# A decoder stack on eight cores: latent scores on four row tiles, work moved into waits, a power mean by logarithms, and more zero matmuls

## The chip, the cores and the metric

The kernel runs on one Trainium2 chip, the same program on 8 cores, each with one sequence of the batch. The cores don't talk to each other. The metric is the device time of the slowest core in microseconds. Each core has five engines with instruction queues of their own, which run in order and meet only at semaphores: PE (TensorE: matmuls into the accumulator banks, psum), DVE (VectorE), ACT (ScalarE), POOL (GpSimd) and SP, which issues the transfers.

## The reference

The input x is 8 sequences of 128 rows of 128 numbers, with a context of the same shape. Twelve blocks follow each other, each adding to x a function of its layer norm:

```
x = x + _L0_attn_ref(_layernorm(x, axis=-1), ...)              # latent attention, causal
x = x + _L0_xattn_ref(_layernorm(x, axis=-1), ctx_1024, ...)   # cross attention, 16 heads of 8
x = x + _L0_ffn_ref(...)
x = x + _L1_attn_ref(...)                                      # phase memory
x = x + _L1_xattn_ref(_layernorm(x, axis=-1), ctx_1024, ...)
x = x + _L1_ffn_ref(...)
x = x + _L2_attn_ref(...)                                      # recurrence over 128 steps
x = x + _L2_xattn_ref(_layernorm(x, axis=-1), ctx_1024, ...)   # attention under a power mean
x = x + _L2_ffn_ref(...)                                       # eight experts, two chosen
x = x + _L3_attn_ref(...)                                      # sparse mask
x = x + _L3_xattn_ref(...)
x = x + _L3_ffn_ref(...)
```

The power mean of `_L2_xattn_ref` ends in

```
attn = jnp.einsum('bqvh,bvha->bqha', attn_weights, v).reshape(b, q_len, hd)
gem = jnp.exp((z_max + jnp.log(attn)) / p) - shift
return gem @ Wout.T
```

## The kernel before

Each block is a stage (L0a, L0x, L0f, L1a, L1x, L1f, L2a, L2x, L2f, L3a, L3x, L3f), written out once for each engine; the order of an engine's instructions is the order in which `programs` are run through, and nothing reorders it. A stage begins with a layer norm (`ln_vector`, `ln_scalar`, `ln_tensor`): DVE takes statistics of the last stage's sum in psum, ACT makes the factor, DVE `normed`, PE turns it (L239), DVE copies it out. While PE has nothing to do, `fill` (L227) issues matmuls of zeros into a bank that is free; how many at each place is in the table FILLS. `start_sum` (L245, L247) puts the residual and the biases of the stage's result into its sum.

Six stages are attention. Five of them (L0a, L0x, L1x, L2x, L3a; not L3x) work by key: the 16 heads are 4 rounds g of 4 slots j, and a head's numbers lie in rows 32g to 32g+31. PE makes the scores with queries along partitions (L740 in L0a, L274 and L277 elsewhere), DVE takes the lowest of each row (L461, L465), POOL (and DVE for the last round) splits it into two bf16 parts (L449, L451). PE makes the scores once more, turned (L429), and takes the lowest off by matmuls with a negated identity (`shift`, L400); ACT exponentiates (L442); PE sums the exponentials by head (L406) and weighs the values (L416). DVE takes the reciprocal of the sums (L470) and multiplies (L473), and an output matmul follows (L770 in L0a, L870 in L0x, L1x and L3a, L866 in L2x). L2x has a tail, `gem`: Ln (L1432) and Exp (L1435) on ACT ahead of L866. L2f then begins with biases of the experts from 3 rows (L1545).

L0a first makes q and k (L697, L698), the bias of the values (L700, which waits for v_heads of DVE, and L718), four products with the head weights (L713: q_lat, q_swap, k_lat, k_swap), the turned context (L721), a map (L724) and `parts` (L726); masks are added by matmuls (L262, L265). The joined weights (L751) are made between the scores of rounds 0, 1 and rounds 2, 3. DVE turns q and k (L627, L632), sums the biases, and makes q_map (L643); POOL adds up k (L684).

Weights come in packs by one queue of SP (L1620 and on): x, C, L0, V0, context, rows, then X0, L1, X1, L2, L3, M2.

## Time and profile before

| | |
|---|---|
| time, median of 3 runs | 234.99 us (234.92 to 235.5) |
| profiled execution: time | 234.68 us |
| profiled execution: span of its slowest core (core 6) | 232.8 us |
| spans of the eight cores | 222.2 to 232.8 us |
| busy on core 6: PE, DVE, ACT, POOL | 90%, 48%, 34%, 13% |

A span runs from a core's first to its last instruction. PE's busy time holds the matmuls of zeros: those of L233 are 54.9 us and those of L227 39.5 us of core 6's 208.7. PEclk in the profile is the granted clock of TensorE as a share of full speed. It is recorded from its first change on, so the first microseconds of a core read as 1.00 whatever they were; the duration of the matmuls there tells the clock.

### The profile page before, as it was taken

To read this page: it belongs to the slowest core of one execution; us is meant where nothing else is said; L and a number is where in the kernel's file an instruction comes from. 1 tells how busy PE (TensorE), PEld (TensorE's weight loads), DVE (VectorE), ACT (ScalarE), POOL (GpSimd) and SP (SyncE) were. 2 spreads that over 40 slices of the span, in tenths; PEclk is the share of its full clock that TensorE was granted. 3 is DMA by queue.
4 is the path that set the end of the run, shared out by engine and by line. 5 is a ranking of instruction groups with operands and counts; after the bars stand their busy time and mean duration, and the time that the engine had idled before them with its cause. 6 is when DMAs were issued, how large, how long until landed. Compare 5 with 4: busy or idle time off the path is not lost.

```text
span 232.8 us, 5783 instructions; the slowest of 8 cores (222.2 to 232.8 us)
## 1 busy us (share of the span) xinstructions
PE 208.7 (90%) x2511; PEld 113.5 (49%) x2513; DVE 110.6 (48%) x295; ACT 80.0 (34%) x284; POOL 31.2 (13%) x70
## 2 busy tenths in 40 slices
PE   6898998979989778999999999999969998979873
PEld 1578784847637433333334333333643455754431
DVE  3583504555656482440431997001621674545655
ACT  3210034348722336233232333335133361315430
POOL 2721001740941000100001000000100000100000
PEclk9997589999999999999999999999995699999999
...
DMA packets 1759, 8.96 MB, mean 38 GB/s; under 512 B 195, under 2 KB 707, under 8 KB 1347
## 3 DMA queue, kind: packets, MB, share of 16 engines
...
q8 instruction: 19, 0.31, 0.6%
q14 instruction: 6, 0.05, 0.1%
HBM read 8.54 MB, written 0.07 MB: 37 GB/s over the span
## 4 chain that ended last, share of the span: by engine, by line
PE 75%; DVE 16%; ACT 4%; issue 3%; DMA 2%; SPq 0%; DVEq 0%
PE psum L233 15%; PE psum L1341 13%; PE psum L227 6%; PE psum L400 4%; PE psum L1561 4%; PE psum L429 3%; PE psum L406 2%; DVE inversesT L470 2%; PE psum L740 2%; DVE normed L203 2%; DMA weights_C<-in_C 2%; PE psum L1545 1%; PE psum L274 1%; PE psum L416 1%; PE psum L277 1%
## 5 line engine op out<-in xcount | busy, mean ns | idle before, releaser
L233 PE MATMUL psum<-zeros 128*32 128x320 bf16 x254 | 54.9, 297 | 0.0
L1341 PEld LDWEIGHTS psum<-scratch,weights_L 128*32 128x32 f32 x1016 | 20.0, 108 | 43.6 <-ACT scratch L1321 43.2
L227 PE MATMUL psum<-zeros 128*128 128x512 bf16 x144 | 39.5, 411 | 1.5 <-DVE zeros L610 1.0
L1321 ACT ACTIVATE scratch<-psum 128x1 f32<-128x1 f32 x128 | 21.9, 171 | 48.0 <-PE psum L1341 47.4
L1341 PE MATMUL psum<-scratch,weights_L 128*32 128x1 f32 x1016 | 30.8, 181 | 2.0
L227 PEld LDWEIGHTS psum<-zeros 128*128 128x128 bf16 x144 | 14.3, 105 | 16.2 <-issue 4.3
L442 ACT ACTIVATE probs<-psum 128x512 f32<-128x512 f32 x20 | 10.4, 603 | 22.3 <-PE psum L400 22.3
L233 PEld LDWEIGHTS psum<-zeros 128*32 128x32 bf16 x254 | 15.7, 96 | 0.0
L183 ACT ACT_TABLE_LOAD x12 | 15.4, 1283 | 0.9 <-PEq L1819 0.7
L449 POOL CAST lowest<-lowest 128x4 bf16<-128x4 f32 x15 | 2.8, 186 | 87.5 <-DVE lowest L461 82.8
L197 DVE BATCH_NORM_STATS2 stats<-psum 128x6 f32<-128x128 f32 x10 | 3.0, 300 | 23.9 <-PE psum L1355 17.4
L470 DVE RECIPROCAL inversesT<-psum 128x128 f32<-128x128 f32 x5 | 4.8, 958 | 18.5 <-PE psum L406 18.5
L556 POOL TENSOR_TENSOR key_blocks_L<-keysT_L,weights_C 128x512 f32<-128x512 f32 x4 | 4.2, 1038 | 55.7 <-DVE keysT_L L544 30.3
L465 DVE TENSOR_REDUCE lowest<-psum 128x4 f32<-128x512 f32 x15 | 9.6, 683 | 3.6 <-PE psum L740 3.5
L214 ACT ACTIVATE log_var<-moments,ln_eps 128x1 f32<-128x1 f32 x12 | 3.5, 294 | 22.6 <-DVE moments L199 22.2
L400 PE MATMUL psum<-minus,lowest 128*128 128x128 bf16 x160 | 10.3, 225 | 0.0
L400 PEld LDWEIGHTS psum<-minus,lowest 128*128 128x128 bf16 x160 | 9.4, 101 | 0.7 <-issue 0.2
L1561 PE MATMUL psum<-weights_M,normedT_padded 128*128 128x512 f32 x16 | 9.6, 746 | 0.0
L406 PE MATMUL psum<-probs,sum_blocks 128*32 128x128 f32 x160 | 8.2, 276 | 0.0
L338 ACT ACTIVATE probs<-psum,lowest 128x128 f32<-128x128 f32 x16 | 5.6, 377 | 3.4 <-DVE lowest L352 3.4
L203 DVE TENSOR_SCALAR normed<-psum,moments,rstd 128x128 f32<-128x128 f32 x10 | 4.1, 410 | 5.2 <-ACT rstd L216 5.2
L208 DVE COPY normedT_padded<-psum 128x128 f32<-128x128 f32 x10 | 2.9, 293 | 7.6 <-PE psum L239 7.6
(389 smaller groups left out, 323.4 us busy)
## 6 DMA issues: line engine op xcount, KB each, us to landing
...
```

The costliest lines, as they stand in the source:

```text
L183: act.preload_act_table_set(name)
L203: vec.tensor_scalar(normed[:], source, moments[:, 0:1], rstd[:], ALU.subtract, ALU.mult).then_inc(vec_done, V.step(f"{s}.xn"))
L227: pe.matmul(target, zeros16[:], over_slots(zeros16[:])[:, 0:target.shape[-1] // T], start=True, stop=True)
L233: pe.matmul(psum[32 * j:32 * j + 32, n, 0:5 * 64], zeros16[:, 0:32], zeros16[:, 0:64].unsqueeze(1).broadcast_to([128, 5, 64]), start=True, ...
L400: last = pe.matmul(scores_of(g)[:, j], lowest16[:, part, h:h + 1].broadcast_to([128, T]), minus16[:], start=False, stop=part == 1, skip_gr ...
L406: last = pe.matmul(psum[LAT * j:LAT * j + LAT, 2, 0:128], sum_blocks[:, LAT * g:LAT * g + LAT], probs[:, g, j], start=first, stop=g == ROU ...
L442: act.activation(probs[:, g].rearrange("p j k -> p (j k)"), bank(TURNED[g]), ACT.Exp, scale=-1.0).then_inc(act_done, A.step(f"{s}.exp{g}"))
L465: vec.tensor_reduce(lowest[:, SLOTS * g:SLOTS * g + SLOTS], slots(bank(g)), AXIS_X, ALU.min).then_inc(vec_done, V.step(f"{s}.lowest{g}"))
L470: vec.reciprocal(inversesT[:], summed_bank).then_inc(vec_done, V.step(f"{s}.inversesT"))
L1321: act.activation(states[:, t:t + 1], bank(2)[:, t:t + 1], ACT.Tanh).then_inc(state_made, 1)
L1341: last = pe.matmul(psum[32 * j:32 * j + 32, 2, t:t + 1], W("L2", "wh", 32 * j, 32), states[:, t - 1:t], start=False, stop=True, skip_group ...
L1561: pe.matmul(hidden_bank(e), normedT, W("M2", "experts", e * 2 * EH, 2 * EH), start=False, stop=True).then_inc(pe_done, P.step(f"{s}.hidden ...
```

## The change

Five things change.

- *L0a.* FILLS first goes from 4 to 8 ahead of q. The value bias matmuls L700 and L718 go behind the first and the second product with head weights. The residual and the bias row of the sum, and the joined weights, go ahead of the wait for q_map; joined weights and values get banks 4 and 6. The 16 scores are issued slot by slot, the four rounds (row tiles) in turn. Only the value bias is left of start_sum, behind the first shift.
- *L0x, L1x, L2x, L3a.* The second half of round 0 goes to bank 7 in place of 5. Without a mask, the turned scores of rounds 0, 1 and 3 are issued without a wait, those of round 2 alone once its bank is read. start_sum goes behind the first shift.
- *Zero matmuls.* Four (result) or six (gem, L2x) are issued behind the last weighing.
- *Gem.* In L2x, ACT takes Ln of the sums and of the weighed values from psum, DVE subtracts, ACT takes Exp. Reciprocal and product are gone there.
- *Names.* `by_key_vector` is cut in two, `by_key_lowest` and `by_key_result`; `sum_up` is written into `weigh`.

PE in L0a from the masks to the first sums, before (scratch holds q_map, k_lat and parts; small the value bias):

```order
L262 MATMUL psum<-causal,ident 128x512 x3
L265 MATMUL psum<-causal,ident 128x256 x2
L740 MATMUL psum<-scratch 128x128 x8
L751 MATMUL psum<-weights_V,scratch 128x128 x4
L740 MATMUL psum<-scratch 128x128 x8
L755 MATMUL psum<-scratch,normedT_padded 128x128
L389 MATMUL psum<-ident,causal 128x512 x4
L429 MATMUL psum<-scratch 128x128 x16
L400 MATMUL psum<-minus,lowest 128x128 x32
L245 MATMUL psum<-residual,weights_C 128x128
L247 MATMUL psum<-rows,ones 128x128
L247 MATMUL psum<-weights_V,small 128x128
```

and after:

```order
L389 MATMUL psum<-causal,ident 128x512 x3
L392 MATMUL psum<-causal,ident 128x256 x2
L768 MATMUL psum<-residual,weights_C 128x128
L770 MATMUL psum<-rows,ones 128x128
L773 MATMUL psum<-weights_V,scratch 128x128 x4
L782 MATMUL psum<-scratch 128x128 x16
L789 MATMUL psum<-scratch,normedT_padded 128x128
L413 MATMUL psum<-ident,causal 128x512 x4
L417 MATMUL psum<-scratch 128x128 x16
L428 MATMUL psum<-minus,lowest 128x128 x8
L798 MATMUL psum<-weights_V,small 128x128
L428 MATMUL psum<-minus,lowest 128x128 x24
```

The residual, the bias row and the four joined matmuls now stand ahead of the scores, which are one run of 16, and one matmul stands between the shifts.

PE in L0x from the zero matmuls behind q to the first sums, before:

```order
L227 MATMUL psum<-zeros 128x512 x2
L274 MATMUL psum<-key_blocks_L,qT 128x256 x2
L277 MATMUL psum<-key_blocks_L,qT 128x512 x3
L245 MATMUL psum<-residual,weights_C 128x128
L247 MATMUL psum<-rows,ones 128x128
L429 MATMUL psum<-qT,key_blocks_L 128x128 x16
L400 MATMUL psum<-minus,lowest 128x128 x32
```

and after:

```order
L228 MATMUL psum<-zeros 128x512 x2
L397 MATMUL psum<-key_blocks_L,qT 128x256 x2
L401 MATMUL psum<-key_blocks_L,qT 128x512 x3
L417 MATMUL psum<-qT,key_blocks_L 128x128 x16
L428 MATMUL psum<-minus,lowest 128x128 x8
L246 MATMUL psum<-residual,weights_C 128x128
L248 MATMUL psum<-rows,ones 128x128
L428 MATMUL psum<-minus,lowest 128x128 x24
```

The two matmuls of start_sum have moved from ahead of the turned scores to between the first shift (8 matmuls) and the other three; within the 16 the first 12 are now rounds 0, 1 and 3.

ACT in L2x from the exponentials to the next layer norm, before:

```order
L442 ACTIVATE probs<-psum 128x512 x4
L1432 ACTIVATE scratch<-resultT 128x128
L1435 ACTIVATE scratch<-scratch,small 128x128
L214 ACTIVATE log_var<-moments,ln_eps 128x1
L216 ACTIVATE rstd<-log_var 128x1
```

and after:

```order
L471 ACTIVATE probs<-psum 128x512 x4
L1476 ACTIVATE log_sums<-psum 128x128
L1478 ACTIVATE scratch<-psum 128x128
L1481 ACTIVATE scratch<-resultT,small 128x128
L215 ACTIVATE log_var<-moments,ln_eps 128x1
L217 ACTIVATE rstd<-log_var 128x1
```

Two Ln read psum where one read DVE's product.

The diff, cut to its core:

```diff
--- before
+++ after
...
-FILLS = dict(start=8, first=4, qk=2, norm=7, mask=3, q=2, score0=0, score1=0, score2=0, turn0=0, turn1=0,
+FILLS = dict(start=8, first=8, qk=2, norm=7, mask=3, q=2, score0=0, score1=0, score2=0, turn0=0, turn1=0,
              weigh0=2, turn2=0, weigh1=0, turn3=2, step=2, experts=5, logits=1, memory=2, waves=6,
-             keys=2, blend=10, ln=2, up=10, hidden=16, down=0)
+             keys=2, blend=10, ln=2, up=10, hidden=16, down=0, result=4, gem=6)
...
+        def first_pair(half):
+            return slots(bank((0, 7)[half]))[:, PAIRS[half]]
+
+        def by_key_masks(pe, mask, groups):
+            for g in groups:
+                if g:
+                    pe.matmul(bank(g), ident16[:], over_slots(mask[:]), start=True, stop=False, skip_group_check=True)
+                else:
+                    for half in range(2):
+                        pe.matmul(first_pair(half), ident16[:], over_slots(mask[:])[:, PAIRS[half]], start=True,
+                                  stop=False, skip_group_check=True)
+
+        def by_query_tensor(pe, s, keys, filled):
+            for half in range(2):
+                pe.matmul(first_pair(half), qT[0:LAT], keys[0:LAT, PAIRS[half]], start=not filled, stop=True,
+                          skip_group_check=True).then_inc(pe_done, P.step(f"{s}.scores0" + "ab"[half]))
+            for g in range(1, ROUNDS):
+                part = slice(LAT * g, LAT * g + LAT)
+                pe.matmul(bank(g), qT[part], keys[part].rearrange("p j k -> p (j k)"), start=not filled, stop=True,
+                          skip_group_check=True).then_inc(pe_done, P.step(f"{s}.scores{g}"))
...
             def fill_turned(g):
                 if mask is not None:
+                    if bank_free:
+                        bank_free(pe, g)
                     pe.matmul(bank(TURNED[g]), mask[:], over_slots(ident16[:]), start=True, stop=False,
                               skip_group_check=True)
+
+            def scores(g, j):
+                pe.matmul(scores_of(g)[:, j], key(g, j), query(g, j), start=mask is None and j == 0, stop=False,
+                          skip_group_check=True)
...
             fill_turned(0)
-            fill_turned(1)
+            fill_turned(3)
+            if mask is None:
+                for j in range(SLOTS):
+                    for g in EARLY_TURNED:
+                        scores(g, j)
             pe.wait_ge(vec_done, V.after(f"{s}.lowest0a"))
             fill_turned(2)
+            fill_turned(1)
+            for j in range(SLOTS):
+                for g in (range(ROUNDS) if mask is not None else (2,)):
+                    scores(g, j)
+            shift(0)
             pe.wait_ge(vec_done, V.after(f"{s}.lowest0b"))
-            fill_turned(3)
-            for j in range(SLOTS):
-                for g in range(ROUNDS):
-                    pe.matmul(scores_of(g)[:, j], key(g, j), query(g, j), start=mask is None and j == 0, stop=False,
-                              skip_group_check=True)
-            for g in range(ROUNDS):
+            before_second(pe)
+            for g in range(1, ROUNDS):
                 shift(g)
-            before_values(pe)
             for g in range(ROUNDS):
                 weigh(g, g == 0)
...
                     if name == "q_lat":
@@ -714,6 +743,10 @@
                                          qk[name[0] == "k"], start=True, stop=True)
                     last.then_inc(pe_done, P.step(f"{s}.{name}"))
                     if name == "q_lat":
+                        pe.wait_ge(vec_done, V.after(f"{s}.v_heads"))
+                        pe.matmul(psum[0:LAT, 0, 0:H], W("C", "k_lat"), v_heads, start=True, stop=True).then_inc(
+                            pe_done, P.step(f"{s}.bias_parts"))
+                    if name == "q_swap":
                         pe.wait_ge(act_done, A.after(f"{s}.bias_parts"))
                         pe.matmul(bank(1, H), W("L0", "l2o_all", part=slice(0, LAT)), bias_parts, start=True,
                                   stop=True).then_inc(pe_done, P.step(f"{s}.bias_out"))
...
-                for g in range(1, ROUNDS):
-                    fill_mask(pe, g, ident16[:], over_slots(causal16[:]))
+                by_key_masks(pe, causal16, (1, 2, 3))
+                pe.wait_ge(vec_done, V.after(f"{s}.k_swap"))
+                by_key_masks(pe, causal16, (0,))
+                pe.matmul(out_bank(n), ident, residual[:], start=False, stop=False, skip_group_check=True)
+                pe.wait_ge(loaded["rows"], 16)
+                pe.matmul(out_bank(n), ones[0:1], row("cproj"), start=False, stop=False, skip_group_check=True)
+                pe.wait_ge(act_done, A.after(f"{s}.parts"))
+                for r in range(ROUNDS):
+                    last = pe.matmul(joined_bank, slots(parts)[:, r], slots(W("V0", "l2o"))[:, r], start=r == 0,
+                                     stop=r == ROUNDS - 1)
+                last.then_inc(pe_done, P.step(f"{s}.joined"))
                 pe.wait_ge(vec_done, V.after(f"{s}.q_map"))
-                fill_mask(pe, 0, ident16[:], over_slots(causal16[:]))
                 pe.wait_ge(pool_done, G.after(f"{s}.k_turned"))
-                for g in range(ROUNDS):
-                    for j in range(SLOTS):
+                for j in range(SLOTS):
+                    for g in range(ROUNDS):
                         part = slice(LAT * g, LAT * g + LAT)
-                        last = pe.matmul(score_bank(g, j), slots(q_map)[part, j], slots(k_lat)[part, j], start=False,
-                                         stop=j == SLOTS - 1 or g == 0 and j == 1)
+                        target = first_pair(j // 2)[:, j % 2] if g == 0 else slots(bank(g))[:, j]
+                        last = pe.matmul(target, slots(q_map)[part, j], slots(k_lat)[part, j], start=False,
+                                         stop=g > 0 and j == SLOTS - 1 or g == 0 and j == 1, skip_group_check=True)
                         if g == 0 and j % 2:
                             last.then_inc(pe_done, P.step(f"{s}.scores0" + "ab"[j // 2]))
-                    if g:
-                        last.then_inc(pe_done, P.step(f"{s}.scores{g}"))
-                    if g == JOINED_AT:
-
-                        pe.wait_ge(act_done, A.after(f"{s}.parts"))
-                        pe.wait_ge(vec_done, V.after(f"{s}.k_swap"))
-                        for r in range(ROUNDS):
-                            last = pe.matmul(joined_bank, slots(parts)[:, r], slots(W("V0", "l2o"))[:, r], start=r == 0,
-                                             stop=r == ROUNDS - 1)
-                        last.then_inc(pe_done, P.step(f"{s}.joined"))
+                        if g and j == SLOTS - 1:
+                            last.then_inc(pe_done, P.step(f"{s}.scores{g}"))
                 pe.wait_ge(act_done, A.after(f"{s}.joined"))
                 pe.matmul(value_bank, normedT, joined, start=True, stop=True).then_inc(pe_done, P.step(f"{s}.v"))
...
+                def bank_free(pe, g):
+                    if g == 1:
+                        pe.wait_ge(act_done, A.after(f"{s}.v"))
+
+                def value_biases(pe):
                     pe.wait_ge(pool_done, G.after("ones16"))
-                    pe.wait_ge(loaded["rows"], 16)
                     pe.wait_ge(vec_done, V.after(f"{s}.value_bias"))
-                    start_sum(pe, s, n, "cproj", [(value_bias.broadcast_to([128, T]), W("V0", "cproj"))])
+                    pe.matmul(out_bank(n), value_bias.broadcast_to([128, T]), W("V0", "cproj"), start=False,
+                              stop=False, skip_group_check=True)
 
                 def latent(tile):
                     return lambda g, j: slots(tile)[LAT * g:LAT * g + LAT, j]
 
-                by_key_tensor(pe, s, latent(q_map), latent(k_lat), values["self"], causal16, values_there)
+                by_key_tensor(pe, s, latent(q_map), latent(k_lat), values["self"], causal16, bank_free, value_biases)
...
-                if alibi is None:
-                    by_key_vector(vec, s)
+                if alibi is not None:
+                    softmax_vector(vec, s)
+                    return
+                by_key_lowest(vec, s)
+                if tail:
+                    tail["vector"](vec)
                 else:
-                    softmax_vector(vec, s)
+                    by_key_result(vec, s)
...
+                if alibi is not None:
+                    pe.wait_ge(vec_done, V.after(f"{s}.q"))
+                    softmax_tensor_scores(pe, s, keys, key_ready, True, lambda g: bias(3) if g == 1 else None)
+                    softmax_tensor_results(pe, s, table)
+                else:
+                    pe.wait_ge(act_done, A.after(f"{s}.residual"))
+                    if mask is not None:
+                        by_key_masks(pe, mask, (0,))
+                    pe.wait_ge(vec_done, V.after(f"{s}.q"))
+                    key_ready(pe)
+                    by_query_tensor(pe, s, keys, mask is not None)
                     by_key_tensor(pe, s, lambda g, j: qT[LAT * g:LAT * g + LAT],
-                                  lambda g, j: keys[LAT * g:LAT * g + LAT, j], table, mask)
-                else:
-                    softmax_tensor_results(pe, s, table)
+                                  lambda g, j: keys[LAT * g:LAT * g + LAT, j], table, mask,
+                                  before_second=lambda pe: start_sum(pe, s, n, bias_row, tail["more"] if tail else ()))
+                    fill(pe, bank(0), FILLS["gem" if tail else "result"])
...
+                act.wait_ge(pe_done, P.after(f"{s}.summed"))
+                act.activation(log_sums[:], summed_bank, ACT.Ln).then_inc(act_done, A.step(f"{s}.log_sums"))
+                act.wait_ge(pe_done, P.after(f"{s}.weighed"))
+                act.activation(log_result, weighed_bank, ACT.Ln, scale=2.0 ** LOG_LIFT).then_inc(
+                    act_done, A.step(f"{s}.log_result"))
                 act.wait_ge(vec_done, V.after(f"{s}.result"))
-                act.activation(log_result, resultT[:], ACT.Ln, scale=2.0 ** LOG_LIFT).then_inc(
-                    act_done, A.step(f"{s}.log_result"))
-                act.wait_ge(act_done, A.after(f"{s}.log_result"))
-                act.activation(gem, log_result, ACT.Exp, scale=p_inv, bias=gem_bias).then_inc(
+                act.activation(gem, resultT[:], ACT.Exp, scale=p_inv, bias=gem_bias).then_inc(
...
+        def gem_vector(s):
+            def vector(vec):
+                vec.wait_ge(act_done, A.after(f"{s}.log_sums"))
+                vec.wait_ge(act_done, A.after(f"{s}.log_result"))
+                vec.tensor_tensor(resultT[:], log_result, log_sums[:], ALU.subtract).then_inc(
+                    vec_done, V.step(f"{s}.result"))
+
...
```

## Rows read from the trace of the kernel before

**Rows 1.** Spans and granted clocks of four of the cores.

```profile
core 1: 230.3 us, clock 0.962
...
core 3: 222.2 us, clock 1.000
...
core 6: 232.8 us, clock 0.954
core 7: 225.9 us, clock 0.996
```

**Rows 2.** Stretches of core 6: length, PE busy (matmuls), granted clock, DMA share, GB/s.

```profile
20.20:30.40 10.20, 10.20 (x73) 0.50 0.92 318
173.80:184.00 10.20, 10.20 (x22) 0.50 0.00 0
```

**Rows 3.** The same view of two stretches of core 1.

```profile
7.90:14.60 6.70, 4.97 (x21) 0.50 0.98 308
171.70:181.90 10.20, 10.20 (x20) 0.50 0.00 0
```

**Rows 4.** Chain that ended last, core 6: start, length, engine and line, instructions.

```profile
18.44 1.64 PE psum L740 x16
```

**Rows 5.** Timeline of core 3, stage L0a: start, length, engine, line, [idle before, releaser].

```profile
5.61 1.03 PE L227 MATMUL psum<-zeros 128*128 128x512 bf16 x4
...
8.93 0.23 PE L700 MATMUL psum<-scratch,weights_C 128*32 128x16 f32 x2 [1.60 <-DVE scratch L624]
...
9.54 1.05 PE L713 MATMUL psum<-scratch 128*128 128x128 f32 x8
...
17.01 0.39 PE L265 MATMUL psum<-causal,ident 128*128 128x256 bf16 x2 [0.70 <-DVE scratch L643]
...
17.33 1.71 PE L740 MATMUL psum<-scratch 32*128 32x128 f32 x16
...
18.97 1.16 PE L751 MATMUL psum<-weights_V,scratch 128*128 128x128 f32 x8
...
21.25 1.29 DVE L465 TENSOR_REDUCE lowest<-psum 128x4 f32<-128x512 f32 x2 [1.48 <-PE psum L740]
...
25.88 0.44 PE L245 MATMUL psum<-residual,weights_C 128*128 128x128 f32 x2
...
27.08 0.43 PE L406 MATMUL psum<-probs,sum_blocks 128*32 128x128 f32 x8
...
30.29 0.49 PE L770 MATMUL psum<-weights_V,resultT 128*128 128x128 f32 x2 [0.20 <-DVE resultT L473]
...
30.61 1.67 PE L227 MATMUL psum<-zeros 128*128 128x512 bf16 x7
```

**Rows 6.** Timeline of core 3, stage L0x.

```profile
35.12 0.49 PE L245 MATMUL psum<-residual,weights_C 128*128 128x128 f32 x2
...
35.78 1.17 PE L429 MATMUL psum<-qT,key_blocks_L 32*128 32x128 f32 x32
...
36.88 1.96 PE L400 MATMUL psum<-minus,lowest 128*128 128x128 bf16 x32
...
41.98 0.49 PE L870 MATMUL psum<-weights_X,resultT 128*128 128x128 f32 x2 [1.26 <-DVE resultT L473]
```

**Rows 7.** Timeline of core 3, end of stage L2x.

```profile
165.47 0.96 DVE L470 RECIPROCAL inversesT<-psum 128x128 f32<-128x128 f32 x1 [2.75 <-PE psum L406]
...
166.86 0.31 ACT L1432 ACTIVATE scratch<-resultT 128x128 f32<-128x128 f32 x1 [2.36 <-DVE resultT L473]
167.20 0.49 ACT L1435 ACTIVATE scratch<-scratch,small 128x128 f32<-128x128 f32 x1
...
167.75 0.49 PE L866 MATMUL psum<-weights_L,scratch 128*128 128x128 f32 x2 [2.13 <-ACT scratch L1435]
```

**Rows 8.** Timeline of core 7, start of stage L0a.

```profile
6.66 1.91 PE L227 MATMUL psum<-zeros 128*128 128x512 bf16 x4
...
19.42 1.71 PE L740 MATMUL psum<-scratch 32*128 32x128 f32 x16
```

45 lines of the change are left out of this document (17 added, 28 removed).

## The prediction

> **What bounds the kernel now.** The span of every core and its mean granted clock come first [rows 1]. The work is the same on all eight cores, yet the spans run from 222.2 to 232.8 us. Core 3 never loses the clock; core 6, the slowest, loses it twice, for 10.2 us each time, and the two stretches stand at 0.50, which is 1.2 GHz in place of 2.4 [rows 2]. Its first latent score starts at 18.44 us, on core 3 at 17.33 [rows 4, 5], so 1.1 of the 10.6 us between the two cores is a later start, and the two falls cost 9.5, some 4.8 each. The second place is no accident of core 6: core 1 falls there as well [rows 3]. PE idles there behind the weighing of stage L2x (2.13 us on core 3, where no fall follows [rows 7]) and then issues biases with 3 rows. The third loss is at the start: on core 7 the zero matmuls ahead of q still take 0.48 us each (four in 1.91), and its first latent score comes at 19.42 [rows 8]; it has no later fall and ends at 225.9, 3.7 behind core 3. So the end is set by PE twice over: by its clock on the slowest core, and by its own chain on every core.
>
> The chain is then read on core 3, where no fall disturbs it, in time order. In stage L0a [rows 5] PE is busy or waited for from the first score at 17.33 to the output matmul L770 at 30.29, 12.96 us. In L0x [rows 6] it runs without a gap from the scores to the end of the weighing, and then waits 1.26 us for the result; L1x is alike. In L2x the wait is 2.13 us [rows 7].
>
> **The change, part by part, in warm-clock time.**
>
> *Start of L0a* [rows 5]. An f32 matmul is two instructions; of 128 columns each takes 0.107 us (16 in 1.71), of 512 four times that, and a zero matmul takes 0.22 (seven in 1.67, less the last one's tail). The bias matmul L700 waits 1.60 us for v_heads and holds the four groups of head weights behind it. It moves behind q_lat, so that q_lat needs only q. Against that, four more zero matmuls stand ahead of q: the old four start at 5.61 on core 3, eight end near 7.4, and with 0.9 us for q and its copy q_lat can start near 8.3 in place of 9.54. From there PE has 4 x 0.9 (the four groups), 0.1 (context), 0.9 (map), 0.9 (parts), 0.65 and 0.25 (masks), 0.45 (residual and bias row, moved here) and 0.9 (the joined weights, L751, moved here): 7.7 us, ending at 16.1. DVE's q_map is then no longer last: it ended at 17.0, where L265 waited 0.70 us for it, and its inputs come 1.3 us earlier. First score at 16.1 in place of 17.33: **-1.2**. This term depends on the clock. On a core that warms as late as core 7, eight zero matmuls at 0.48 (estimate, from its four in 1.91 [rows 8]) end over 10, q_lat starts no earlier than before, and the 1.6 us of work moved ahead of the scores (0.45, 0.9, 0.25) is not all paid by waits: I take **+0.6** there, between -0.3 (waits of 0.45 and 0.70 us absorb it) and +1.6. The bias row must have landed; nothing shows its landing, but its neighbours in the queue are used before 15 us, so I count nothing for it.
>
> *Latent scores.* Before, eight and eight matmuls of 32 rows in a row, each group on one row tile: 1.71 us [rows 5], twice. After, four row tiles in turn, the form of L429 (same shapes, 16 matmuls), which takes 35.78 to 36.88, 1.10 us [rows 6]. That saves 2.2 us. The joined weights between them (1.1) are gone to the start. Of the three matmuls L245 and L247 that stood between shift and weighing, 25.88 to 27.08, 1.2 us, one stays: 0.8 saved. So 4.1 us leaves 12.96: **-4.1**, on every core. What could be late next is DVE: its reductions, 0.65 us a group (two in 1.29 [rows 5]), now come behind one another, and the last is split some 4 us after the first score; the last shift needs it 5 us after. The earlier shifts need POOL's split, 0.4 us behind each reduction, and have it. So the cover is 1 us; without it the shifts would wait for the rest. The phases, queued behind the reductions on DVE, delay nobody.
>
> *Cross stages L0x, L1x, L2x.* Here I expect a loss. Before, start_sum (35.12 to 35.78) covers the wait for the lowest values, and 16 matmuls follow in 1.10 [rows 6]. Now 12 of the 16 go first on three row tiles, and the four of group 2 follow alone on a single one. Single-tile matmuls take 0.107 each instruction [rows 5]; eight in a row are 0.85, and the twelve on three tiles need 0.85 too, since each tile has its eight. Together 1.7, against 1.10. start_sum only moves behind the first shift. As PE has no wait in this stretch to hide it, the weighing ends 0.6 later; exp0 starts earlier, but the exps are not last. **+0.6 in each of three stages, +1.8.** Bounds: 0 (if the four slip under the tail of the twelve) and +0.9.
>
> On rows alone the two matmuls of start_sum take 0.66 for 0.43 of streaming (four instructions at 0.107). The Trainium skill, TensorEngine Tiling (Array Packing), Tiling Modes, says that a change of tiling mode drains TensorE; start_sum used to stand between two runs on row tiles and now stands between two on the whole array. By that rule most of the 0.23 goes, and the three stages would lose 1.2 in place of 1.8. No row shows a drain by itself: L751, on the whole array, starts 0.07 before the end of the row-tiled L740 ahead of it [rows 5], so I keep the larger figure.
>
> *L3a* keeps its order but for one matmul of start_sum behind the first shift; its PE work is the same: -0.1.
>
> *Gem.* The reciprocal of 0.96 us leaves the chain [rows 7]. Before, from the end of the sums: 0.96, product 0.3, Ln 0.31, Exp 0.49, and the steps between. After: the Ln of the sums (0.31, beside the last weighing), Ln of the weighed 0.31, difference 0.3, Exp 0.49: **-0.7**, between -0.4 and -1.0. No table load is added, Ln and Exp being used here already.
>
> *Zero matmuls behind the weighing.* Four at 0.22 are 0.9 us in L0x, L1x and L3a, under a wait of 1.26; six are 1.3 in L2x, under a wait of about 1.6 that is left. At full clock they cost nothing. At half clock they are 1.7 and 2.6 us, and the next matmul would be 0.4 and 1.0 late. What they are to do is the largest term: PE no longer idles ahead of the biases of L2f. The residual gap is about 0.3 us in place of 2.13, and waits of the size that L0x has (1.26 [rows 6]) let the clock fall neither on core 3 nor on core 6, whose two stretches make up its mean of 0.954. In L0a the waits of 0.70 ahead of the scores and behind them are gone, too. I take both falls as gone: -9.5 on core 6.
>
> **The sum.** The profiled execution took 234.68 us, its slowest core spans 232.8, so 1.9 lies outside; its time is within 0.2% of the runs' median of 234.99. Core 3: 222.2 - 1.2 - 4.1 + 1.8 - 0.7 - 0.1 = 217.9. Core 6: 232.8 - 9.5 - 4.1 + 1.0 + 0.3 (its start is between the two) = 220.5. Core 7: 225.9 + 0.6 - 4.1 + 1.8 - 0.7 - 0.1 = 223.4. Core 1, cold for 6.7 us early on [rows 3], would without its second fall stand at 230.3 - 4.8 = 225.5, level with core 7, and is counted with it. The latest core sets the time: **223.4 + 1.9 = 225.3 us**, 4% below before. What is late next is the core that warms last, which the change does not help.
>
> **Rivals.** (1) *The clock still falls ahead of the experts* on some core: the 3-row biases stay where they are, and the gap of 0.3 may grow if gem is slower than its rows. For it: two of the cores shown have the fall now. Against: 1.3 us of PE work fills the hole. Time: 4.8 more on a core between 220.5 and 223.4, 227.2 to 230.1. (2) *No core warms late*: the extra zero matmuls bring core 7's kind to full clock earlier; then the slowest is core 6's kind, 220.5 + 1.9 = 222.4, and less if the cross stages lose nothing: 220.6. (3) *Latent scores don't run side by side*, because the operands differ from L429's: 2.2 is lost again, 227.5. (4) *The clock falls in the cross stages*, at the four matmuls of group 2, where a single row tile of four is at work for 0.85 us, right behind the wait for q. Against it: L740 held 16 such in a row, and in L0a core 6 alone fell. A fall costs 4.8: one gives 230.1, two 234.9, the same as before, and three, one in each cross stage on one core, 239.7, which is **slower**. It decides from the third fall on.
>
> **Chances.** A measurement of this kernel can tell about 0.3% from no change, 0.7 us. The forecast 0.52, its own range 223.5 to 227; rival 1 0.20; rival 2 0.15; rival 3 0.05; rival 4 0.08, of which 0.03 at two falls and 0.05 at three. So faster 0.92, within 0.3% 0.03, slower 0.05. The range reaches from rival 2 with a larger gain in L0a (1.5 us of error in terms summed on one core) to rival 1 with 1 us above its end: 219 to 231.
>
> **What would show it.** In the changed profile: the 16 latent scores in about 1.1 us; from the first of them to the output matmul some 8.9 in place of 12.96; in L0x 1.7 us for the second run of scores, and the end of the weighing 0.6 later after the first scores; from the last weighing matmul to the output matmul of L2x 1.6 us, nearly all filled; a granted clock of 1.00 on all cores from 13 us to the end. Wrong it would be if a core shows 0.50 beyond 13 us, if the bias row or DVE holds PE ahead of the latent scores, or if the run of scores in L0x takes 1.1 as before.

## The result and the profile after

| | before | changed |
|---|---|---|
| median of 4 runs | 234.95 us (232.94 to 235.5) | 225.91 us (224.17 to 227.61) |
| profiled execution, its slowest core | 234.68 us, 232.8 us | 224.4 us, 222.6 us |

The ratio is 0.956, with a 95% interval of 0.943 to 0.970: faster. The forecast was 225.3 us, with a range of 219 to 231. In three of the six executions of the changed kernel that are on record, and in some of the experiments, two or more cores had a mean granted clock 4 to 5% under the others'; the ratios leave such runs out (except where it is said), and the others of the changed kernel, called undisturbed from here on, took 223.33, 224.17 and 224.40 us.

The view of all cores answers to [rows 1]: span and mean granted clock of the changed kernel.

```profile
core 0: 222.6 us, clock 0.996
core 1: 221.5 us, clock 0.992
core 2: 221.2 us, clock 0.988
core 3: 219.9 us, clock 1.000
core 4: 219.5 us, clock 1.000
core 5: 222.3 us, clock 0.996
core 6: 221.4 us, clock 0.992
core 7: 220.2 us, clock 1.000
```

The spread of 10.6 us between the cores has become 3.1. What is below 1.000 is lost ahead of 12 us (3.4 us at 0.50 on cores 1, 2 and 6) or in the last 2 us of the span, behind the last matmul (cores 0, 2 and 5). A stretch at half clock later than that is called a fall here. The two stretches in which core 6 had fallen [rows 2] read as follows now (length, then busy time of PE, PEld, DVE, ACT and POOL, then granted clock, DMA share, GB/s):

```profile
20.20:30.40 10.20, 10.00 (x182) 7.93 (x182) 6.17 (x17) 3.60 (x9) 2.21 (x7) 1.00 0.92 311
173.80:184.00 10.20, 9.99 (x48) 5.59 (x46) 7.26 (x28) 4.97 (x12) 0.00 (x0) 1.00 0.01 2
```

In the same 10.2 us PE gets through 182 matmul instructions where it had got through 73, and through 48 where it had 22, though not the same ones, as the stages lie elsewhere now. On all eight cores the stretch from L2x's output matmul to the end of the experts (its last line, L1583 before, L1638 now) takes 14.85 us; before it took 19.7 to 19.8 on the three cores with a fall of 10.2 us.

Stage L0a on core 3, which is at full clock from 5.2 us on, answers to [rows 5]:

```profile
6.98 1.89 PE L228 MATMUL psum<-zeros 128*128 128x512 bf16 x8
...
9.59 1.12 PE L742 MATMUL psum<-scratch 128*128 128x128 f32 x8
...
10.64 0.24 PE L747 MATMUL psum<-scratch,weights_C 128*32 128x16 f32 x2
...
11.89 0.39 PE L751 MATMUL psum<-scratch,weights_L 32*128 32x16 f32 x2
...
16.34 0.74 DVE L673 TENSOR_SCALAR scratch<-psum,weights_V 128x512 f32<-128x512 f32 x1
...
16.83 0.39 PE L768 MATMUL psum<-residual,weights_C 128*128 128x128 f32 x2
17.14 0.48 PE L770 MATMUL psum<-rows,ones 1*128 1x128 f32 x2
...
17.56 1.16 PE L773 MATMUL psum<-weights_V,scratch 128*128 128x128 f32 x8
18.65 1.17 PE L782 MATMUL psum<-scratch 32*128 32x128 f32 x32
...
27.52 0.49 PE L807 MATMUL psum<-weights_V,resultT 128*128 128x128 f32 x2 [0.20 <-DVE resultT L503]
```

All 32 instructions of the 16 latent scores (L782) now take 1.17 us. From the first of them to the output matmul L807 it is 8.87 us, and it was 12.96. But the stage's first half did not get shorter. Times from the start of the span do not compare it: in this execution the first weights landed later on core 3, and the turn of the normed input (L240, L239 before) starts at 6.85 in place of 5.47. From that turn to the first latent score it is 11.80 us now, and it was 11.86. q_map (L673) ends at 17.08, and PE still has L770 and L773 to do: it no longer waits for q_map, it is late itself.

Core 0, now the slowest, is at half clock up to 12.5 us and answers to core 7 [rows 8]:

```profile
6.82 3.62 PE L228 MATMUL psum<-zeros 128*128 128x512 bf16 x8
...
11.94 1.34 PE L742 MATMUL psum<-scratch 128*128 128x128 f32 x8
...
21.22 1.17 PE L782 MATMUL psum<-scratch 32*128 32x128 f32 x32
```

The eight zero matmuls take 3.62 us there; from the turn (6.58) to the first latent score it is 14.64 us, against 13.00 on core 7 before.

The cross stage L0x of core 3 [rows 6]:

```profile
32.25 1.65 PE L417 MATMUL psum<-qT,key_blocks_L 32*128 32x128 f32 x32
33.84 0.62 PE L428 MATMUL psum<-minus,lowest 128*128 128x128 bf16 x8
34.30 0.44 PE L246 MATMUL psum<-residual,weights_C 128*128 128x128 f32 x2
...
34.67 0.48 PE L248 MATMUL psum<-rows,ones 1*128 1x128 f32 x2
35.08 1.51 PE L428 MATMUL psum<-minus,lowest 128*128 128x128 bf16 x24
35.74 1.57 ACT L471 ACTIVATE probs<-psum 128x512 f32<-128x512 f32 x3 [0.65 <-PE psum L428]
...
39.74 0.49 PE L914 MATMUL psum<-weights_X,resultT 128*128 128x128 f32 x2 [0.29 <-DVE resultT L503]
```

The run of turned scores takes 1.59 us to the first shift, against 1.10. The output sums now stand between the first shift and the others, for 0.78 us, and ScalarE waits 0.65 us for the second shift with only the first exponential done. From L807 to L914 it is 12.22 us; before, from L770 to L870, 11.69.

The end of L2x on core 3 [rows 7], from the start of its turned scores to the output matmul L910:

```profile
158.15 1.65 PE L417 MATMUL psum<-qT,key_blocks_L 32*128 32x128 f32 x32
...
160.19 0.44 PE L246 MATMUL psum<-residual,weights_C 128*128 128x128 f32 x2
...
160.47 0.39 PE L248 MATMUL psum<-weights_L,small 128*128 128x128 f32 x2
...
160.69 1.50 PE L428 MATMUL psum<-minus,lowest 128*128 128x128 bf16 x24
...
163.93 0.28 ACT L1476 ACTIVATE log_sums<-psum 128x128 f32<-128x128 f32 x1 [1.01 <-PE psum L435]
164.01 1.47 PE L228 MATMUL psum<-zeros 128*128 128x512 bf16 x6
...
164.52 0.29 DVE L1490 TENSOR_TENSOR resultT<-scratch,log_sums 128x128 f32<-128x128 f32 x1 [3.56 <-ACT scratch L1478]
164.85 0.49 ACT L1481 ACTIVATE scratch<-resultT,small 128x128 f32<-128x128 f32 x1 [0.43 <-DVE resultT L1490]
165.40 0.49 PE L910 MATMUL psum<-weights_L,scratch 128*128 128x128 f32 x2
```

The reciprocal is gone, gem takes 1.5 us from the logarithm of the sums to the output matmul, and the six zero matmuls fill that time: L910 shows no idle time ahead of it, where there were 2.13 us.

### The profile page after: what moved, and what is told of

Its sections match the earlier page's. It is cut to its first block, busy times and chain, and to the rows that moved or that the text cites. A ratio compares the mean times of both kernels' runs of the same rounds, so it can differ in the third digit from the quotient of the medians.

```text
span 222.6 us, 5830 instructions; the slowest of 8 cores (219.5 to 222.6 us)
## 1 busy us (share of the span) xinstructions
PE 204.8 (92%) x2535; PEld 111.2 (50%) x2535; DVE 109.6 (49%) x294; ACT 80.7 (36%) x285; POOL 31.2 (14%) x70
## 3 DMA queue, kind: packets, MB, share of 16 engines
q1 hardware_dynamic: 1734, 8.60, 12.5%
## 4 chain that ended last, share of the span: by engine, by line
PE 78%; DVE 12%; ACT 3%; issue 3%; DMA 2%; SPq 0%; DVEq 0%
PE psum L234 15%; PE psum L1385 14%; PE psum L228 8%; PE psum L428 4%; PE psum L1616 3%; PE psum L417 3%; PE psum L435 2%; PE psum L742 2%; DVE normed L204 2%; DVE inversesT L500 2%; DMA weights_C<-in_C 2%; PE psum L441 2%; PE psum L240 1%; PE psum L263 1%; PE psum L397 1%
## 5 line engine op out<-in xcount | busy, mean ns | idle before, releaser
L228 PE MATMUL psum<-zeros 128*128 128x512 bf16 x166 | 44.8, 407 | 1.0 <-DVE zeros L640 1.0
L228 PEld LDWEIGHTS psum<-zeros 128*128 128x128 bf16 x166 | 16.3, 104 | 18.3 <-issue 4.7
L471 ACT ACTIVATE probs<-psum 128x512 f32<-128x512 f32 x20 | 10.9, 598 | 20.9 <-PE psum L428 20.7
L428 PE MATMUL psum<-minus,lowest 128*128 128x128 bf16 x160 | 10.6, 219 | 0.0
L500 DVE RECIPROCAL inversesT<-psum 128x128 f32<-128x128 f32 x4 | 3.8, 958 | 11.9 <-PE psum L435 11.9
L1616 PE MATMUL psum<-weights_M,normedT_padded 128*128 128x512 f32 x16 | 7.6, 610 | 0.0
L490 DVE TENSOR_REDUCE lowest<-psum 128x2 f32<-128x256 f32 x10 | 4.2, 425 | 5.2 <-PE psum L397 2.9
```

The costliest lines, as they stand in the source:

```text
L228: pe.matmul(target, zeros16[:], over_slots(zeros16[:])[:, 0:target.shape[-1] // T], start=True, stop=True)
L428: last = pe.matmul(scores_of(g)[:, j], lowest16[:, part, h:h + 1].broadcast_to([128, T]), minus16[:], start=False, stop=part == 1, skip_gr ...
L471: act.activation(probs[:, g].rearrange("p j k -> p (j k)"), bank(TURNED[g]), ACT.Exp, scale=-1.0).then_inc(act_done, A.step(f"{s}.exp{g}"))
L500: vec.reciprocal(inversesT[:], summed_bank).then_inc(vec_done, V.step(f"{s}.inversesT"))
L1616: pe.matmul(hidden_bank(e), normedT, W("M2", "experts", e * 2 * EH, 2 * EH), start=False, stop=True).then_inc(pe_done, P.step(f"{s}.hidden ...
```

## The experiments

The question was which part earns what. The theory was the forecast's: the zero matmuls give back the two falls of the clock, the latent stage gives 4.1 us, the cross stages lose half a microsecond each.

**Undoing one part at a time.** *Without the zero matmuls behind the weighing:*

```diff
-             keys=2, blend=10, ln=2, up=10, hidden=16, down=0, result=4, gem=6)
+             keys=2, blend=10, ln=2, up=10, hidden=16, down=0, result=0, gem=0)
```

> The changed kernel without the zero matmuls behind the weighing of the cross stages, of the third layer's attention and ahead of gem. Theory: these matmuls hold TensorE's clock, so that without them the clock falls again on some cores at the experts (granted clock 0.50 for some 10 us, as on cores 1 and 6 before), the stretch from L2x's output matmul to the end of the experts takes 16.5 to 19.8 us there instead of 14.85, and the kernel takes 226 to 231 us. Rival: the shorter gem alone has taken the gap away (the last weighing matmul to the output matmul is 1.72 us and was 2.53); then all cores stay at 1.00, that stretch stays at 14.85 us, and the time is that of the changed kernel, 224 to 227 us.

224.93 us (223.87 to 226.9, 4 runs), ratio to before 0.961 (0.948 to 0.975). One core of eight fell ahead of the experts, for 3.4 us; that stretch took 16.45 us on it and 14.85 on the others. The time cannot be told from the changed kernel's. Neither side had it: the fall comes back, but on one core and for 3.4 us, and so in the changed kernel the zero matmuls are not alone in holding the clock.

*Latent scores one row tile after the other:*

```diff
-                for j in range(SLOTS):
-                    for g in range(ROUNDS):
+                for g in range(ROUNDS):
+                    for j in range(SLOTS):
```

> The changed kernel with the 16 latent scores of L0a issued as before, one row tile after the other, all else as changed. Theory: the four row tiles work side by side, so the run of 16 takes 1.1 us with them in turn by head and the fourfold of a matmul in each (1.7 us, as before the change) without; the stage from the first latent score to the output matmul goes from 8.87 to about 10.5 us, some 1.6 of them because the last score bank, on which the reductions wait, is done later, and the kernel gains 1 to 2 us. Rival: the reductions by VectorE, 0.3 to 0.4 us each, pace the stage, so that the first bank is there earlier when rows go in turn, and the stage stays within 0.5 us of 8.87.

225.62 us (224.55 to 225.96, 4 runs), ratio 0.967 (0.959 to 0.975). Core 3:

```profile
18.22 2.82 PE L782 MATMUL psum<-scratch 32*128 32x128 f32 x32
...
28.73 0.49 PE L807 MATMUL psum<-weights_V,resultT 128*128 128x128 f32 x2 [0.20 <-DVE resultT L503]
```

The run takes 2.82 us in place of 1.17, and the stage 10.51 in place of 8.87: all of the 1.65 us reaches the end of the stage. (The 1.7 of the expectation is half the run; the row of before counts 16 of its 32 instructions.) So of the 4.1 us 1.64 come from the four row tiles side by side. The other 2.45 are, by the rows of core 3, 1.08 for the joined weights and 0.84 for two of the three matmuls of the output sum, which were moved out of the stretch, and 0.53 because the scores are one run: one tile after the other they took 1.64 us twice before, in two runs, and take 2.75 up to the next matmul here, in one.

*The cross stages as before:* the sums started first, all 16 turned scores in one run, and the second half of the first scores in its old bank.

```diff
-            if mask is None:
-                for j in range(SLOTS):
-                    for g in EARLY_TURNED:
-                        scores(g, j)
+            if mask is None:
+                before_second(pe)
             pe.wait_ge(vec_done, V.after(f"{s}.lowest0a"))
...
+            if mask is None:
+                pe.wait_ge(vec_done, V.after(f"{s}.lowest0b"))
             for j in range(SLOTS):
-                for g in (range(ROUNDS) if mask is not None else (2,)):
+                for g in range(ROUNDS):
                     scores(g, j)
             shift(0)
             pe.wait_ge(vec_done, V.after(f"{s}.lowest0b"))
-            before_second(pe)
+            if mask is not None:
+                before_second(pe)
```

> The changed kernel with the three cross stages as before: the output sums are started ahead of the turned scores, all 16 turned scores go in one run after the first minima, and the second half of the first scores goes back to its bank. The zero matmuls stay. Theory: the two runs of turned scores, one of 12 and one of 4, cost L0x and L1x 0.53 us each, so the stage from start of L0x (end of L0a's output matmul) takes 11.7 instead of 12.2 us, L1x 15.1 instead of 15.6, L2x within 0.2 of itself, and the kernel is 0.9 to 1.3 us faster than the changed one. Rival: the half microsecond is not the split but the order of the shift and the sums; then undoing both brings the same, but the run of second scores stays above 1.4 us. Second rival: the clock falls at the joins again and the time is above 226.

222.97 us (222.94 to 223.49, 4 runs), ratio 0.957 (0.950 to 0.964), 0.4 to 1.4 us under the changed kernel's three undisturbed runs. L0x takes 11.72 us (12.22 changed), L1x, from the end of the bias row in L1a's sum to its own output matmul, 15.11 (15.62), L2x from the last matmul of the recurrence to the output matmul 12.37 (12.57). Sums, turned scores and shifts of L0x, core 3:

```profile
31.99 0.49 PE L246 MATMUL psum<-residual,weights_C 128*128 128x128 f32 x2
...
32.62 1.17 PE L417 MATMUL psum<-qT,key_blocks_L 32*128 32x128 f32 x32
...
33.73 1.96 PE L428 MATMUL psum<-minus,lowest 128*128 128x128 bf16 x32
```

This stretch is 0.63 + 1.11 + 1.89 = 3.63 us up to the first weighing at 35.62; with the change it is 1.59 + 0.46 + 0.78 + 1.45 = 4.28, and starts 0.15 earlier after the stage's start. That is the half microsecond, and 0.48 of it is the split run of turned scores. No core fell. The theory held in size and place.

*Four zero matmuls ahead of the first projection in place of eight:*

```diff
-FILLS = dict(start=8, first=8, qk=2, norm=7, mask=3, q=2, score0=0, score1=0, score2=0, turn0=0, turn1=0,
+FILLS = dict(start=8, first=4, qk=2, norm=7, mask=3, q=2, score0=0, score1=0, score2=0, turn0=0, turn1=0,
```

> The changed kernel with 4 zero matmuls ahead of the first projection, as before, in place of 8. Theory: the 4 more cost a core whose clock is still at 0.50 about 0.24 us each, so a late-warming core reaches its first latent score 1 us earlier (14.64 us after the turn of the normed input becomes 13.6), and a warm core nothing or 0.4; the time goes down by 0 to 1 us. Rival: they are what keeps the clock up or raises it early; then more cores have 0.50 between 5 and 25 us, as before (6.8 to 10.2 us long), and the time is 1 to 4 us longer.

223.08 us (222.1 to 223.22, 4 runs), ratio 0.956 (0.948 to 0.964). Core 1, at half clock to 12.2 us:

```profile
6.66 1.91 PE L228 MATMUL psum<-zeros 128*128 128x512 bf16 x4
...
10.08 1.91 PE L742 MATMUL psum<-scratch 128*128 128x128 f32 x8
...
20.02 1.17 PE L782 MATMUL psum<-scratch 32*128 32x128 f32 x32
```

From the turn (6.42) to the first latent score it is 13.60 us, 1.04 less than with eight; on cores at full clock from 5.3 us on it is 11.47, 0.33 less. No core shows 0.50 between 13 us and the end of the experts. The four more matmuls only cost, and most on the cores that set the time.

**One part alone, on the kernel before.** *Zero matmuls alone* (the last line of the attention's TensorE program, and the two counts):

```diff
-             keys=2, blend=10, ln=2, up=10, hidden=16, down=0)
+             keys=2, blend=10, ln=2, up=10, hidden=16, down=0, result=4, gem=6)
...
+                if alibi is None:
+                    fill(pe, bank(0), FILLS["gem" if tail else "result"])
                 if tail:
```

> The kernel before with one part of the change alone: the zero matmuls behind the weighing of the cross stages, the third layer's attention and ahead of gem. Theory (that of the forecast): they alone hold the clock, so no core falls to 0.50 ahead of the experts, L2x's output matmul to the end of the experts takes 14.85 us on all cores in place of 16.5 to 19.8, and the kernel takes 229 to 231 us, on which the start of the late-warming cores remains. Rival (what the changed kernel without them shows, where one core of eight fell, for 3.4 us): the end of the gem chain is what counts and the zero matmuls do little; then falls of 6.8 to 10.2 us remain on three or more cores and the time is 233 to 235.

230.1 us (229.81 to 230.27, 4 runs), ratio 0.987 (0.980 to 0.994). Ahead of the experts one core fell, for 6.8 us, where five had. But three cores, 3, 5 and 6, now fell in L0a, and their stage took 17.7 us in place of 12.96. Core 6 of this kernel, same stretch and columns as above:

```profile
20.20:30.40 10.20, 10.20 (x75) 8.08 (x75) 3.58 (x11) 0.92 (x3) 0.96 (x5) 0.50 0.94 322
```

These three cores set the time. The zero matmuls do what was forecast of them at the experts, nearly; the other fall is not theirs.

*Gem by logarithms alone:*

```diff
+            if s == "L2x":
+                vec.wait_ge(act_done, A.after(f"{s}.log_sums"))
+                vec.wait_ge(act_done, A.after(f"{s}.log_result"))
+                vec.tensor_tensor(resultT[:], scratch[:, 20, 384:512], log_sums[:], ALU.subtract).then_inc(
+                    vec_done, V.step(f"{s}.result"))
+                return
...
-                act.wait_ge(vec_done, V.after(f"{s}.result"))
-                act.activation(log_result, resultT[:], ACT.Ln, scale=2.0 ** LOG_LIFT).then_inc(
+                act.wait_ge(pe_done, P.after(f"{s}.summed"))
+                act.activation(log_sums[:], summed_bank, ACT.Ln).then_inc(act_done, A.step(f"{s}.log_sums"))
+                act.wait_ge(pe_done, P.after(f"{s}.weighed"))
+                act.activation(log_result, weighed_bank, ACT.Ln, scale=2.0 ** LOG_LIFT).then_inc(
                     act_done, A.step(f"{s}.log_result"))
-                act.wait_ge(act_done, A.after(f"{s}.log_result"))
-                act.activation(gem, log_result, ACT.Exp, scale=p_inv, bias=gem_bias).then_inc(
+                act.wait_ge(vec_done, V.after(f"{s}.result"))
+                act.activation(gem, resultT[:], ACT.Exp, scale=p_inv, bias=gem_bias).then_inc(
```

> The kernel before with another part of the change alone: gem by logarithms, with no zero matmuls behind the weighing. Theory: the gap behind the last weighing of L2x becomes 0.8 us shorter (last weighing start to output matmul 2.53 to 1.72 us), which by itself is worth 0.6 to 0.8 us on every core; the falls ahead of the experts remain on some cores, since TensorE still idles there, and the time is 232 to 235. Rival: the shorter gap alone keeps the clock; then no or one core falls, that stretch takes 14.85 us on nearly all cores, and the time is 229 to 231.

234.45 us (229.16 to 234.87, 5 runs), not to be told from before. Four cores of eight fell ahead of the experts, for 3.4 to 10.2 us. From the recurrence to L2x's output matmul it is 12.34 us on all eight cores, against 13.15 on core 3 before: 0.81 us, and nothing for the clock. The theory held.

*The latent stage alone:* the changed kernel with cross stages and gem as before, no zero matmuls behind the weighing, four ahead of the first projection (what the change does in the third layer's attention stays in).

```diff
-FILLS = dict(start=8, first=8, qk=2, norm=7, mask=3, q=2, score0=0, score1=0, score2=0, turn0=0, turn1=0,
+FILLS = dict(start=8, first=4, qk=2, norm=7, mask=3, q=2, score0=0, score1=0, score2=0, turn0=0, turn1=0,
...
-             keys=2, blend=10, ln=2, up=10, hidden=16, down=0, result=4, gem=6)
+             keys=2, blend=10, ln=2, up=10, hidden=16, down=0, result=0, gem=0)
...
-                if tail:
-                    tail["vector"](vec)
-                else:
-                    by_key_result(vec, s)
+                by_key_result(vec, s)
...
```

> The change of the latent stage alone: L0a as changed with 4 zero matmuls ahead of the first projection; cross stages, gem and the ends of the stages as before, no zero matmuls behind the weighing. What it settles: which part takes away the fall of the clock inside L0a, which three cores of eight still have with the zero matmuls alone. Theory: the new order of L0a does, since TensorE has next to no idle time in it; then no core has 0.50 between 15 and 40 us in any execution, the stage takes 8.87 us on all cores, the falls ahead of the experts remain (3 to 5 cores, 3.4 to 10.2 us), and the time is 228 to 231. Rival: it comes and goes from run to run whatever the order; then one or more cores take some 13 to 14 us for the stage and the time is 231 to 234.

227.93 us (226.23 to 228.11, 4 runs), ratio 0.976 (0.969 to 0.982) over all four. In the profiled execution, of 228.11 us, cores 6 and 7 end last and stand at a granted clock of 0.81 from 175.5 us to the end; core 6 (columns as above):

```profile
176.00:220.00 44.00, 39.96 (x300) 23.71 (x301) 22.26 (x64) 15.61 (x58) 1.15 (x6) 0.81 0.00 1
```

Two more runs have a pair of cores with means of 0.949 to 0.956; the one without took 226.23, and that is the time to compare with. L0a takes 8.87 us on six cores, 9.05 and 9.18 on the others; none fell there. Ahead of the experts seven of eight fell, for 3.4 to 10.2 us. So the order of L0a takes its own fall away, and leaves the other as it was. The four row tiles are not what does it, nor the place of the joined weights: no core fell in L0a with the scores one tile after the other, nor with the joined weights behind them (below). Among what is left are the waits of 1.60 and 0.70 us ahead of the scores, which the new order does not have; no run takes one of them away alone.

**What belongs together.** *Two parts undone at once* (the diffs of four matmuls and of the cross stages together):

```diff
-FILLS = dict(start=8, first=8, qk=2, norm=7, mask=3, q=2, score0=0, score1=0, score2=0, turn0=0, turn1=0,
+FILLS = dict(start=8, first=4, qk=2, norm=7, mask=3, q=2, score0=0, score1=0, score2=0, turn0=0, turn1=0,
...
-            before_second(pe)
+            if mask is not None:
+                before_second(pe)
```

> The changed kernel with 4 zero matmuls ahead of the first projection and the cross stages' turned scores in one run behind the started output sums, that is with two of its parts undone. If the two gains add: 1.15 us from the stages (0.50, 0.51 and 0.14 us on core 3) on the 223.1 us of the version with 4 matmuls alone, so 221.4 to 222.4 us, and no core with 0.50 later than 14 us. Rival: the slowest core is set by how late its clock comes up and not by the matmuls; then 222.5 to 224 as each alone.

222.37 us (222.09 to 222.81, 6 runs), ratio 0.954 (0.948 to 0.960), no fall after 11 us. It is 0.6 to 0.7 under each alone, and its slowest run is 0.5 under the fastest of the changed kernel; by the ratios to before, whose intervals overlap (0.954 and 0.956), the two cannot be told apart. The gains add, if not fully: late cores start their latent scores 13.6 us after the turn, and they set the time.

*The same without the zero matmuls behind the weighing:*

```diff
-             keys=2, blend=10, ln=2, up=10, hidden=16, down=0, result=4, gem=6)
+             keys=2, blend=10, ln=2, up=10, hidden=16, down=0, result=0, gem=0)
```

> The version with 4 zero matmuls ahead of the first projection and the turned scores in one run, without the zero matmuls behind the weighing. Theory: with gem by logarithms alone four cores of eight fell ahead of the experts, with the cross stages split one of eight; the cross stage's order then does not matter for the clock and the zero matmuls do, so one to four cores fall (3.4 to 10.2 us) and the time is 223.5 to 229. Rival: the changed start and L0a have moved L2x out of the place where it falls; then none falls and the time stays at 222 to 223.

224.8 us (224.42 to 225.59, 4 runs), ratio 0.965 (0.960 to 0.970). Five cores of eight fell ahead of the experts, for 3.4 to 6.8 us. The stretch 165.30 to 172.20 us of core 3, here and then in the version with them (columns as above):

```profile
165.30:172.20 6.90, 6.90 (x15) 2.82 (x14) 2.90 (x14) 2.23 (x5) 0.00 (x0) 0.51 0.00 0
```

```profile
165.30:172.20 6.90, 6.90 (x24) 3.06 (x23) 3.97 (x18) 3.50 (x9) 0.00 (x0) 1.00 0.00 0
```

Here the zero matmuls decide, and are worth 2.4 us. Without them one core falls with the split of the turned scores and eight matmuls at the start, and five fall with neither. The mean clocks of the other executions agree: four to six cores between 0.975 and 0.983 in each of this version, none under 0.991 in the two undisturbed ones of the first experiment. Why was not tried.

*No zero matmul ahead of the first projection:*

```diff
-FILLS = dict(start=8, first=4, qk=2, norm=7, mask=3, q=2, score0=0, score1=0, score2=0, turn0=0, turn1=0,
+FILLS = dict(start=8, first=0, qk=2, norm=7, mask=3, q=2, score0=0, score1=0, score2=0, turn0=0, turn1=0,
```

> The version with the turned scores in one run and the zero matmuls behind the weighing, with no zero matmul ahead of the first projection in place of 4 (the changed kernel has 8). Theory: a core whose clock is at 0.50 there pays for them, so the first projection comes up to 1.4 us earlier after the turn on cores that are not up, which set the time; 221 to 222.2 us against 222.37. Rival: they bring the clock up; then more cores stay at 0.50 until 12 us or later, the first latent score comes later on them, and the time is 222.5 to 224.

Ratio 0.951 (0.946 to 0.956) on three undisturbed runs of 221.16 to 222.15 us (all seven: 221.16 to 226.79): not to be told from four. On late cores (core 0 of both) the first projection comes 0.93 us after the turn in place of 1.94, but the first latent score 13.55 in place of 13.61: the clock came up at 13.2 us in place of 12.4, and what was won is lost in the head weights at half clock. The three times lie in the expected 221 to 222.2, but the mechanism did not hold: the projection came up to 1.0 us earlier and the scores did not.

**The step that failed.** Two runs took apart the work ahead of the latent scores. *Joined weights behind the scores:*

```diff
-                pe.wait_ge(act_done, A.after(f"{s}.parts"))
-                for r in range(ROUNDS):
-                    last = pe.matmul(joined_bank, slots(parts)[:, r], slots(W("V0", "l2o"))[:, r], start=r == 0,
-                                     stop=r == ROUNDS - 1)
-                last.then_inc(pe_done, P.step(f"{s}.joined"))
                 pe.wait_ge(vec_done, V.after(f"{s}.q_map"))
...
+                pe.wait_ge(act_done, A.after(f"{s}.parts"))
+                for r in range(ROUNDS):
+                    last = pe.matmul(joined_bank, slots(parts)[:, r], slots(W("V0", "l2o"))[:, r], start=r == 0,
+                                     stop=r == ROUNDS - 1)
+                last.then_inc(pe_done, P.step(f"{s}.joined"))
                 pe.wait_ge(act_done, A.after(f"{s}.joined"))
```

> The changed kernel with the joined weights of L0a behind the 16 latent scores in place of ahead of them. Theory: between the end of the head weights and the first weighing TensorE is never free, so the place of the 1.09 us makes no difference: the first latent score comes 1.1 us earlier, the stretch from it to the output matmul grows by 1.1 to 1.5 us, and their sum (turn of the normed input to the output matmul, 20.67 us on a warm core) stays or grows by 0.4. Rival (by which the forecast counted on them being hidden in idle time): there is room behind the scores while VectorE reduces, and the sum falls by 0.5 to 1.1 us.

224.61 us (224.58 and 224.64). On core 3:

```profile
17.97 1.15 PE L777 MATMUL psum<-scratch 32*128 32x128 f32 x29
...
19.05 1.16 PE L785 MATMUL psum<-weights_V,scratch 128*128 128x128 f32 x8
...
20.56 0.49 PE L789 MATMUL psum<-scratch,normedT_padded 128*128 128x128 f32 x2 [0.35 <-ACT scratch L697]
```

From the head weights to the first score (17.76) it is 7.50 us in place of 9.06, from there to the output matmul 10.57 in place of 8.87: together 18.07 against 17.93. The place makes a difference of 0.14 us, within the 0.35 us in which PE waits for ScalarE's copy. *One of the four products of the joined weights* (the other three are left out, so the values are not the reference's):

```diff
-                for r in range(ROUNDS):
+                for r in range(1):
...
-                                     stop=r == ROUNDS - 1)
+                                     stop=r == 0)
```

> The changed kernel with one of the four products that make up the joined weights of L0a (three of four left out, which changes the values), in the same place. All four take 1.09 us of TensorE between the end of q_map and the first latent score. Theory: L0a is bound by TensorE's work from the first projection to the last weighing, so three quarters of that work, 0.75 to 0.85 us, come off the start of the latent scores (head weights to first score 9.06 us becomes 8.2 to 8.3) and the stretch from the first score to the output matmul stays at 8.87. Rival: something else (the minima of VectorE, a copy by ScalarE) ends last behind the scores, and 0.3 us or more of it is lost again in that stretch, or the first score does not come earlier.

223.8 us (223.73 and 223.86). Core 6, at full clock from 5.2 us on:

```profile
16.04 0.49 PE L773 MATMUL psum<-weights_V,scratch 128*128 128x128 f32 x2
16.45 1.17 PE L782 MATMUL psum<-scratch 32*128 32x128 f32 x32
```

The products take 0.41 us in place of 1.09, the head weights reach the first score in 8.39 us in place of 9.06, and the stretch behind stays at 8.88, as on five more cores (9.04 on core 7; 9.86 on core 1, 0.76 of it in a stop for which the profile shows no cause). What is taken from TensorE's work comes off the stage one to one, if a little less than expected. Both runs say the same: L0a is bound by TensorE's work from the head weights to the weighing, and there is no idle time in which to hide a matmul.

## Why the prediction was right, and where it was not

The time of 225.3 came within 0.6 us of the median, and is 0.9 to 2.0 above the undisturbed runs. Step by step:

**Both falls gone: right, for two reasons in place of one.** Taking one part after the other, each version from the third on differing from the one above it in one part only:

| version | median, us | fell ahead of the experts | fell in L0a |
|---|---|---|---|
| before | 234.6 (last set of runs) | 5 of 8 cores | 1 |
| latent stage changed, four matmuls at the start | 226.23 (one run without cores at 0.81) | 7 | 0 |
| and gem by logarithms | 224.8 | 5 | 0 |
| and zero matmuls behind the weighing | 222.37 | 0 | 0 |
| and cross stages split | 223.08 | 0 | 0 |
| and eight matmuls at the start: the changed kernel | 223.33 to 224.40 | 0 | 0 |

Gem by logarithms makes 1.4 us here and 0.81 on a core; the falls of its version are shorter, too (6.8 us at most, against 10.2 in the row above). The fall ahead of the experts is held off by the zero matmuls, as the step from the third row to the fourth shows: none of 56 cores fell there in the profiled executions of the changed kernel and of the six variants that keep both them and gem by logarithms and whose clock shows nothing else. In the changed kernel itself they cannot be shown to be needed: without them one core of eight fell, and the time was the same. What else holds the clock there stays open. The fall in L0a is another matter: with the old order 4 of 24 cores have it, with the new one none of 88. The forecast named this (the waits gone) in half a sentence and put its price into the -9.5 us of both falls; that it is the waits is not shown, only that it is the new order. A fall was sized at 4.8: 4.73 measured in L0a, 4.9 at the experts for the long ones.

**Latent scores -4.1: right**, 4.09 us on core 3. The run itself got 2.2 us shorter, as said, but 1.64 of that is the row tiles and 0.53 the one run. DVE stayed covered, as said.

**Cross stages +0.6 each: right in L0x and L1x (0.53 both), too much in L2x (some 0.2).** The sum is 1.26, and 1.8 was forecast. Turned scores took 1.59 (1.7). The difference between the stages is the output sum: behind the first shift it takes 0.78 us in L0x and 0.50 in L2x, and ahead of the scores, as in the third experiment, 0.63 and 0.65. L2x has matmuls on the whole array only, L0x a bias row of one partition among them. The Trainium skill, TensorEngine Tiling (Array Packing), Tiling Modes, says that a change of tiling mode drains TensorE. By that rule the forecast estimated 1.2 for the three stages, 0.4 each. The total agrees, but no stage does: 0.53, 0.53 and 0.20. In L2x, where the changes of mode around the sum are gone, the sum got shorter, as the rule has it; in L0x it got longer. If the bias row counts as such a change, that agrees too, but no run here shows it by itself.

**Start of L0a -1.2: wrong.** It was -0.06 on core 3, and on the late-warming core 0 +1.64 where +0.6 was taken, with +1.6 as the end of the range. q_lat started 2.74 us after the turn, as forecast (2.83). What failed is the next sentence of that step, "From there PE has 4 x 0.9 (the four groups) ... 7.7 us": it took 9.06. The four groups took 1.05, 1.09 and 1.89 for the last two, 0.43 more; the two small matmuls that move in between, L747 and L751, were left out of the sum and take 0.16 and 0.32 with their joins; the residual and bias row took 0.73 where 0.45 was counted, the joined weights 1.09 where 0.9 was. That q_map would no longer be last was right: it ends 10.23 us after the turn, 11.48 before. On the late cores 1.04 of the 1.64 is the four additional zero matmuls, as the fourth experiment shows; the rest, 0.6, is what was forecast for the whole.

**Gem -0.7: right**, 0.81 alone; with L2x's loss it leaves 0.58.

**Zero matmuls behind the weighing at no cost: right.** L0x takes 11.71 us with them and without.

**The sum** was right by luck, because two errors met. On core 0 the start cost 1.0 more than forecast. But the base of the late cores, core 7's 225.9, held 1.6 us that have nothing to do with the kernel's order. The view of transfers of the last 13 us shows the write of the output, its size and its time to landing; core 7 before, and core 0 after:

```profile
out_x<-residual SPq DMA_DIRECT2D x1, 64.0 KB, 3.1
```

```profile
out_x<-residual SPq DMA_DIRECT2D x1, 64.0 KB, 1.5
```

On core 3 before it was 1.6. The forecast carried core 7's long write along as if it were part of a late start; without that the same sum gives 223.7. Core 3 was forecast at 217.9 and took 219.9, of which 1.4 is the later landing of its first weights and 0.6 the terms. None of the rivals came true. The time of the second, 222.4 if no core warms late, is that of the version with two parts undone, by chance: its late cores are still late.
